# Building one-hots for sixteen columns in one comparison, and scattering 150 columns instead of 200, in a graph network's sorting stage

### What does this kernel compute?

```python
def graph_conv(x, row, col, etype, W):
    N, C = x.shape
    idx = row * N_EDGE_TYPE + etype
    gathered = x[col]
    s = jax.ops.segment_sum(gathered, idx, num_segments=N * N_EDGE_TYPE)
    cnt = jax.ops.segment_sum(jnp.ones((col.shape[0],), x.dtype), idx, num_segments=N * N_EDGE_TYPE)
    col_data = s / jnp.maximum(cnt, 1.0)[:, None]
    return col_data.reshape(N, N_EDGE_TYPE * C) @ W
...
edge_index = jnp.stack([src, dst])
x = _layernorm(x + _L0_gnn_ref(x, ..., edge_index, edge_type_7, batch0), axis=-1)
x = _layernorm(x + _L1_gnn_ref(x, edge_index, ...), axis=-1)
```

### Which lines change?

The number of columns that TensorE places grows from 8 to 10 of every 16 (250 in all), and GpSimd scatters the other 150. Instead of one comparison for each column and one-hot, VectorE compares a ramp, in which every value stands 16 times in a row, with the keys of 16 columns at once. The one-hot of one column then has its elements 16 values of two bytes (10 values for the lanes) apart: TensorE reads nodes and bins with that step, ScalarE the lanes. The chunks stay one comparison for each column. There are two buffers of 16 columns instead of rings, keys in fp16, and 4 instead of 5 feature buffers. ScalarE makes the ramp in the stage before.

```diff
--- before.py
+++ after.py
@@ -37,7 +37,8 @@
 EXTRA = 48
 TROWS = BLOCKS * P
 TCODE = 4096
-SLOTS8 = 8
+SLOTS10 = 10
+SCATTERED = [c for c in range(COLS) if c % STEP >= SLOTS10]
 BOTH = 32 + BLOCKS
 UNITS = [(g, k) for g in range(-(-BLOCKS // 4)) for k in range(CH // P)]
 ACCW = CH + 2 * HEADS
@@ -156,11 +157,13 @@
         self.n_i, self.n, self.first, self.first_edge = sb("n_i", [BOTH, 1], INT32), sb("n", [BOTH, 1]), sb("first", [BOTH, 1]), sb("first_edge", [BOTH, 1])
         self.starts = sb("starts", [32, CHUNKS + EXTRA])
 
-    def buffers(self, nc, ctx, name, slots=STEP):
+    def buffers(self, nc, ctx, name, slots=STEP, lanes=True):
 
         def sb(n, shape, dt=FP32):
             return ctx.enter_context(nc.sbuf_tensor(name + n, shape, dt))
-        self.lanes, self.highs, self.lows = (sb(n, [P, slots, P], FP16) for n in ("lanes", "highs", "lows"))
+        self.highs, self.lows = (sb(n, [P, slots, P], FP16) for n in ("highs", "lows"))
+        if lanes:
+            self.lanes = sb("lanes", [P, slots, P], FP16)
         self.chunks = sb("chunks", [P, slots, CHUNKS], FP16)
         self.p_hi, self.p_lo = (ctx.enter_context(nc.psum_tensor(name + n, [P, 512], FP32)) for n in ("p_hi", "p_lo"))
 
@@ -281,6 +284,7 @@
         step(v.tensor_scalar(tj, ti, P - 1, None, ALU.bitwise_and))
         step(v.tensor_scalar(ti, ti, 7, None, ALU.arith_shift_right))
         v.tensor_copy(lane, tj)
+        v.tensor_copy(S.lane_h[:, :], tj)
         step(v.tensor_copy(chunk, ti))
         step(v.scalar_tensor_tensor(pos, lane, float(CHUNKS), chunk, ALU.mult, ALU.add))
         step(v.tensor_copy(S.dest[:, :], pos))
@@ -297,12 +301,14 @@
         v.tensor_scalar(self.lanes[:, slot, :], S.col_h[:, 0:P], self.lane[:, e], None, ALU.is_equal)
         return v.tensor_scalar(self.chunks[:, slot, :], S.col_h[:, :], self.chunk[:, e], None, ALU.is_equal)
 
-    def scale_column(self, act, n, slot, c):
+    def scale_column(self, act, n, slot, c, lanes=None):
 
         e = bass.ds(c, 1)
         act.wait_ge(self.spread, n + 1)
-        act.mul(self.highs[:, slot, :], self.lanes[:, slot, :], self.hi[:, e])
-        act.mul(self.lows[:, slot, :], self.lanes[:, slot, :], self.lo[:, e]).then_inc(self.scaled, 1)
+        if lanes is None:
+            lanes = self.lanes[:, slot, :]
+        act.mul(self.highs[:, slot, :], lanes, self.hi[:, e])
+        act.mul(self.lows[:, slot, :], lanes, self.lo[:, e]).then_inc(self.scaled, 1)
 
     def move_column(self, pe, slot):
 
@@ -523,6 +529,8 @@
                     load_nodes(act, g)
                 act.wait_ge(cleared, 1)
                 load_nodes(act, 6)
+                act.wait_ge(shaped, 1)
+                act.copy(S.ramp[:, :, :], S.col_h[:, 0:BINS + 1].unsqueeze(2).to_broadcast([P, BINS + 1, STEP]))
                 for unit in range(len(UNITS)):
                     N.keep(act, unit)
                 N.take_root(act, S)
@@ -972,7 +980,8 @@
     PART = STEP // NQ
     W = TYPES * CH
     acted, made, out = (sem(name + n) for n in ("acted", "made", "out"))
-    stored = [sem(f"{name}stored{n}") for n in range(U)]
+    NY = 4
+    stored = [sem(f"{name}stored{n}") for n in range(NY)]
     with ExitStack() as ctx:
         def sb(n, shape, dt=FP32):
             return ctx.enter_context(nc.sbuf_tensor(name + n, shape, dt))
@@ -980,12 +989,14 @@
         def pb(n):
             return ctx.enter_context(nc.psum_tensor(name + n, [P, 512], FP32))
         ht = [sb(f"ht{n}", [P, KC, U * P]) for n in range(2)]
-        y = [sb(f"y{n}", [P, W]) for n in range(U)]
+        y = [sb(f"y{n}", [P, W]) for n in range(NY)]
         p_y = [pb(f"py{n}") for n in range(NQ)]
         if move:
             E, counts, sorted_codes, scattered_i = move
-            E.buffers(nc, ctx, name, SLOTS8)
-            nodes, bins = sb("nodes", [P, STEP, P], FP16), sb("bins", [P, STEP, BINS + 1], FP16)
+            E.buffers(nc, ctx, name, SLOTS10, False)
+            nodes = [sb(f"nodes{n}", [P, P, STEP], FP16) for n in range(2)]
+            bins = [sb(f"bins{n}", [P, BINS + 1, STEP], FP16) for n in range(2)]
+            lanes = [sb(f"lanes{n}", [P, P, SLOTS10], FP16) for n in range(2)]
             p_bins = pb("bins_p")
             marked, binned, scattered, brought = (sem(name + n) for n in ("marked", "binned", "scattered", "brought"))
         if rank:
@@ -997,18 +1008,18 @@
             def _(sp):
                 for b in range(BLOCKS):
                     sp.wait_ge(out, (b + 1) * NQ)
-                    sp.dma_start(out_rows[b * P:(b + 1) * P, :, :], y[b % U][:, :].rearrange("p (t c) -> p t c", t=TYPES)).then_inc(stored[b % U], 16)
+                    sp.dma_start(out_rows[b * P:(b + 1) * P, :, :], y[b % NY][:, :].rearrange("p (t c) -> p t c", t=TYPES)).then_inc(stored[b % NY], 16)
                 if move:
-                    sp.wait_ge(scattered, 16 * (COLS // 2))
+                    sp.wait_ge(scattered, 16 * len(SCATTERED))
                     sp.dma_start(scattered_i[:, :], sorted_codes.rearrange("(p c) a -> p (c a)", c=CHUNKS)).then_inc(brought, 16)
                     sp.wait_ge(brought, 16)
-                for u in range(U):
-                    sp.wait_ge(stored[u], 16 * (BLOCKS // U))
+                for u in range(NY):
+                    sp.wait_ge(stored[u], 16 * len(range(u, BLOCKS, NY)))
 
             if move:
                 @block.gpsimd
                 def _(pool):
-                    for c in range(1, COLS, 2):
+                    for c in SCATTERED:
                         pool.indirect_dma_start(sorted_codes, bass.IndirectOffsetOnAxis(ap=S.dest[0:ROWS, c:c + 1], axis=0),
                                                 S.code_i[0:ROWS, c:c + 1], None).then_inc(scattered, 16)
 
@@ -1023,14 +1034,14 @@
                     if b % U == 0 and b + U < BLOCKS:
                         act.wait_ge(made, b * NQ)
                         silu(b // U + 1)
-                    if b >= U:
-                        act.wait_ge(stored[b % U], 16 * (b // U))
+                    if b >= NY:
+                        act.wait_ge(stored[b % NY], 16 * (b // NY))
                     for q, (a, n) in enumerate(QUARTS):
                         if move:
-                            for m in range((b * STEP + q * PART) // 2, (b * STEP + (q + 1) * PART) // 2):
-                                E.scale_column(act, m, m % SLOTS8, 2 * m)
+                            for u in range(q * PART, min((q + 1) * PART, SLOTS10)):
+                                E.scale_column(act, b * SLOTS10 + u, u, b * STEP + u, lanes[b % 2][:, :, u])
                         act.wait_ge(made, b * NQ + (q + 1))
-                        act.copy(y[b % U][:, a:a + n], p_y[q][:, 0:n]).then_inc(out, 1)
+                        act.copy(y[b % NY][:, a:a + n], p_y[q][:, 0:n]).then_inc(out, 1)
 
             @block.tensor
             def _(pe):
@@ -1051,11 +1062,11 @@
                         ins.then_inc(made, 1)
                         if move:
                             for c in range(b * STEP + q * PART, b * STEP + (q + 1) * PART):
-                                pe.wait_ge(marked, c + 1)
-                                pe.matmul(p_bins[:, 0:BINS], nodes[:, c % STEP, :], bins[:, c % STEP, 0:BINS], start=False, stop=False).then_inc(binned, 1)
-                                if c % 2 == 0:
-                                    pe.wait_ge(E.scaled, c // 2 + 1)
-                                    E.move_column(pe, c // 2 % SLOTS8).then_inc(E.moved, 1)
+                                pe.wait_ge(marked, b + 1)
+                                pe.matmul(p_bins[:, 0:BINS], nodes[b % 2][:, :, c % STEP], bins[b % 2][:, 0:BINS, c % STEP], start=False, stop=False).then_inc(binned, 1)
+                                if c % STEP < SLOTS10:
+                                    pe.wait_ge(E.scaled, b * SLOTS10 + c % STEP + 1)
+                                    E.move_column(pe, c % STEP).then_inc(E.moved, 1)
                 if move:
                     pe.matmul(p_bins[:, 0:BINS], S.zeros[:, 0:P], S.zeros[:, 0:BINS], start=False, stop=True)
                     E.open_sums(pe, S, False).then_inc(E.moved, 1)
@@ -1063,16 +1074,22 @@
             @block.vector
             def _(v):
                 if move:
-                    for c in range(COLS):
-                        if c >= STEP:
-                            v.wait_ge(binned, c - STEP + 1)
-                        v.tensor_scalar(nodes[:, c % STEP, :], S.col_h[:, 0:P], S.key_lane[:, c:c + 1], None, ALU.is_equal)
-                        v.tensor_scalar(bins[:, c % STEP, :], S.col_h[:, 0:BINS + 1], S.key_bin[:, c:c + 1], None, ALU.is_equal).then_inc(marked, 1)
-                        if c % 2 == 0:
-                            if c // 2 >= SLOTS8:
-                                v.wait_ge(E.moved, c // 2 - SLOTS8 + 1)
-                            E.spread_column(v, S, c, c // 2 % SLOTS8).then_inc(E.spread, 1)
-                    v.wait_ge(E.moved, COLS // 2 + 1)
```

(19 more changed lines are left out.)

### What does the profiler show before the change?

One profiled execution on the slowest core, in us unless ns is written; L12 is line 12 of the kernel. 1 busy time (PEld: TensorE's weight loads), 2 busy tenths in 40 slices (PEclk: granted clock), 3 DMA queues, 4 the chain that ended last, 5 costly groups with the idle time before them and its releaser, 6 DMA issues. The chain is left out here.

```text
span 3088.2 us, 44663 instructions
## 1 busy us (share of the span) xinstructions
PE 2281.3 (74%) x9522; PEld 1442.7 (47%) x9522; DVE 2200.4 (71%) x6906; ACT 1325.5 (43%) x3162; POOL 1919.9 (62%) x1881
## 2 busy tenths in 40 slices
PE   6999256676668978777873588888883688888870
PEld 3555134443344543333331465566652466665650
DVE  7999168877766758888886366677767367776767
ACT  2676140000004355555553556556531655655621
POOL 1777677777760047777771277777761577777731
PEclk6999667888878999999996767878776677777775
DMA  2333133333343433333332344444440444444431
GB/s 76 95 88 97 28 86 104 105 105 104 105 99 119 151 118 103 104 103 103 103 103 23 110 125 127 123 132 131 133 82 17 140 123 130 129 121 130 122 52 43
DMA packets 158723, 316.02 MB, mean 102 GB/s; under 512 B 35721, under 2 KB 98674, under 8 KB 158578
## 3 DMA queue, kind: packets, MB, share of 16 engines
q0 software_dynamic: 86272, 221.95, 28.2%
q1 hardware_dynamic: 70538, 90.60, 8.6%
q10 hardware_dynamic: 1768, 1.83, 0.2%
HBM read 257.77 MB, written 56.25 MB: 102 GB/s over the span
## 5 line engine op out<-in xcount | busy, mean ns | idle before, releaser
L1448 POOL DMA_INDIRECT g_p_rows<-node_table,by_dst_take x832 | 847.8, 1019 | 433.2 <-issue 245.2
L852 POOL DMA_INDIRECT a_rows<-feature_table,by_src_take x832 | 800.9, 963 | 456.0 <-issue 232.7
L908 PE MATMUL a_bank<-a_rows,a_hots 128*128 128x256 f32 x1664 | 584.6, 455 | 197.3 <-DMA a_rows<-feature_table,by_src_take 110.3
L1652 PE MATMUL g_p_bank<-g_p_rows,g_p_hots 128*128 128x272 f32 x1664 | 658.3, 543 | 58.3 <-DVE g_p_rows L1486 37.3
L1477 DVE TENSOR_TENSOR acc<-acc,g_p_bank 128x272 f32 x832 | 358.6, 431 | 224.8 <-PE g_p_bank L1652 157.2
L908 PEld LDWEIGHTS a_bank<-a_rows,a_hots 128*128 128x128 f32 x1664 | 299.3, 214 | 440.4 <-issue 216.4
L1652 PEld LDWEIGHTS g_p_bank<-g_p_rows,g_p_hots 128*128 128x128 f32 x1664 | 394.4, 257 | 203.0 <-DVE acc L1477 88.1
L626 DVE TENSOR_TENSOR acc<-acc,a_bank 128x256 f32 x832 | 346.5, 416 | 96.3 <-PE a_bank L908 73.9
L603 DVE TENSOR_SCALAR a_hots<-col,by_src_local,weight 128x128 f32<-128x128 f32 x848 | 294.1, 349 | 98.9 <-PE a_bank L908 78.9
L1049 PE MATMUL f_py<-w_sb,f_ht 128*128 128x512 f32 (+1 forms) x800 | 324.6, 549 | 6.8 <-ACT f_ht L1019 6.8
L1012 POOL DMA_INDIRECT sorted_codes<-code_i,dest x200 | 239.4, 1197 | 137.6 <-issue 137.6
(11 more groups left out here) (377 smaller groups left out, 3351.8 us busy)
## 6 DMA issues: line engine op xcount, KB each, us to landing
feature_table<-f_y SPq DMA_DIRECT2D x50, 896.0 KB, 4.3
g_p_lists<-local_rows SPq DMA_DIRECT2D x52, 512.0 KB, 4.0
a_rows<-feature_table,by_src_take POOLq DMA_INDIRECT x832, 2.8
g_p_rows<-node_table,by_dst_take POOLq DMA_INDIRECT x832
node_table<-g_h SPq DMA_DIRECT2D x10, 660.0 KB, 3.4
w_sb<-in_L_gnn_conv_w SPq DMA_DIRECT2D x4, 896.0 KB, 8.7
sorted_codes<-code_i,dest POOLq DMA_INDIRECT x200
out<-x_sb SPq DMA_DIRECT2D x4, 640.0 KB
```

The source lines that it names most:

```text
L852: pool.indirect_dma_start(rows[:, c % RING, :], None, table, bass.IndirectOffsetOnAxis(ap=E.take[:, c:c + 1], axis=0)).then_inc(arrived[c ...
L908: pe.matmul(banks[u % len(banks)][:, 0:CH], hot[:, u % PAIR, :], rows[:, u, :], start=True, stop=True).then_inc(done, 1)
L1448: pool.indirect_dma_start(rows[:, c % SLOTS, 0:HROW], None, node_table, bass.IndirectOffsetOnAxis(ap=E.take[:, c:c + 1], axis=0)).then_inc ...
L1652: pe.matmul(banks[c % BANKS][:, 0:ACCW], hot[:, c % SLOTS, :], rows[:, c % SLOTS, :], start=True, stop=True).then_inc(summed, 1)
```

### How long did it take before?

| | |
|---|---|
| median of 3 runs | 3085.55 us |
| profiled execution | 3089.93 us, span 3088.2 us |
| PE, DVE, ACT, POOL busy over the span | 74%, 71%, 43%, 62% |
| the 200 scatters (L1012) | 239.4 us busy, 1197 ns each |
| bins products on TensorE (L1055) | 400, 79.6 us busy, 240 ns each |
| one-hots of nodes, bins, lanes, chunks on VectorE (L1069, L1070, L297, L298) | 400, 400, 200, 200; 288, 318, 299, 361 ns each |
| scaling by high and low part on ScalarE (L304, L305) | 200 each; 396 and 389 ns each |
| granted TensorE clock, 68 to 323 us and 323 to 378 us | 0.99 and 0.55 |

### What did the forecast say?

The prediction took GpSimd's scatters to bound the placing stage before the change and TensorE after it. From 3085.55 us it took 38 us gained and added 1 us for copies ahead of the stage: 3049 us, range 3040 to 3120.

### Faster or slower?

The kernel now needs 1.8% more time.

The kernel after the change takes 3144.6 us (median of 4 runs, 3142.38 to 3147.98), the kernel before, run beside it, 3086.64 us (3083.38 to 3094.91). The ratio is 1.0185, with a 95% interval from 1.0162 to 1.0207: slower by 58 us, where 3049 us was forecast, 37 us faster. The profiled execution has a span of 3146.2 us.

A forecast was written before the change was run, and what follows sets the result against it.

The forecast's parts named there:

- What bounded the stage: Placing stage: ends on GpSimd's 200 scatters at 377.61 us; with 150, last issued near 300, so TensorE sets the end.
- reading with a step was taken as free on TensorE: TensorE's placing loop: bins products assumed to stay at about 0.075 us each, so TensorE ends at 343 us.
- The likeliest case: Whole kernel: stepped reads free, decoding's add at about 345 us instead of 382.6, 38 us gained, 3049 us.
- The rival: TensorE's 400 bins products: fetched at a quarter of the rate, 0.3 us each, 90 us more, 3139 us; slower 0.25.
- ScalarE has room: ScalarE in the placing loop: scales a quarter more columns, busy for 175.38 of 255 us before, so no cost.
- The sum itself: TensorE's placing loop: fifty more placed columns add 50 x 2 x 0.175 = 17.5 us; decoding's add some 1.2 us later.
- All later stages only start sooner: Stages behind the placing stage: they only start sooner, so the 38 us gained there carries to the kernel's end.
- VectorE: right and without effect: VectorE in the placing loop: makes 16 columns in three long comparisons instead of 40 short ones and keeps up.

### Why was the prediction wrong?

- **What bounded the stage: right.** The forecast read that the placing stage ended on the 200 scatters of GpSimd, 52 us after TensorE, and that with 150 scatters TensorE would set the end. The last scatter was issued at 310.72 us (300 forecast, 377.61 before), and TensorE was the last, 120 us later, at 430.86.
- **The step that failed: reading with a step was taken as free on TensorE.** The likeliest case was set up with "if reading with a step is free". It isn't. The 400 products that count nodes and bins stream 175 values that the change laid 32 bytes apart, and each went from 0.075 us from start to start to between 0.30 and 0.315 us, on an engine that was busy for 254.75 of 255 us already. **This is the main cause of the slowdown: with the bins alone laid in a row again, the kernel took 3082.65 us instead of 3144.6 (3086.64 before).** The loop of 25 blocks had taken TensorE 325.7 - 68.3 = 257 us; with the change it took 430.9 - 62.5 = 368 us. With the bins in a row it took 364.6 - 61.6 = 303 us.
- **It is the streamed operand, not the loaded one.** The nodes, the other operand of the same products, are loaded as weights with the same step, and a load takes 145 ns instead of 98. With the nodes alone laid in a row a load took 99 ns, and the kernel 3148.03 us: nothing was gained. With bins and nodes both in a row it took 3082.34 us, with the bins alone 3082.65: beside unstepped bins the step of the nodes costs nothing either.
- **What the price of the step follows.** In a kernel with three steps side by side, the same product of 175 values took 0.29 us with a step of 16 bytes, 0.14 us with 8 and 0.078 us with 4. The Trainium skill says of this, in "Advanced Engine Details and Errata", section "SBUF Cachelines", that SBUF has lines of 16 bytes, that accesses which each go to another line are penalized, and that at least two hits on a line are needed to absorb the latency. The runs agree on the 16 bytes and on the penalty. They differ on the two hits: with two values to a line (the step of 8 bytes) the product still took twice its time, and four (the step of 4 bytes) made it free.
- **The rival was named, at nearly its size, and underweighted.** The forecast's strongest way to a slower kernel was a fetch at a quarter of the rate: 0.3 us a product, 90 us more, 3139 us. That came within 6 us of the measured 3144.6, and yet lay outside the range, whose top was 3120, with slower at 0.25. Its mechanism and its 90 us were right: with bins and lanes in a row the loop took 278 us, with the change 368. That the total came so near was partly luck. The 3049 us that it started from was 12 us too low (3060.69 measured with bins and lanes in a row), and in the profiled executions the loop of the change began 6 us earlier than that kernel's (62.5 against 68.5 us), which no term of the forecast foresaw. The rows that the forecast drew on show no streamed operand of TensorE with a step, and an engine with 0.25 us to spare in 255 has no room for an unmeasured read.
- **A second step that failed: "ScalarE has room".** It scales the lanes of the placed columns, now read 20 bytes apart. One scaling stood 0.42 us after the other instead of 0.29, and 500 of them make 65 us more. In the kernel with the change this cost nothing: TensorE was slower still, and its records show no wait for scaled lanes. It appeared once the bins were in a row, when TensorE waited for scaled lanes 60 times, 15.1 us in all, though ScalarE was busy for only 263 of the 303 us. With the lanes laid in a row as well, the kernel took 3060.69 us instead of 3082.65, and the loop 346.8 - 68.5 = 278 us instead of 303.
- **The sum itself, without the steps: right in kind, too large by ten us.** Two more placed columns a block were put at 17.5 us on TensorE. In the kernel with bins and lanes in a row (10 of 16 columns placed, 150 scattered, nodes still with a step) the loop grew from 257 to 278 us, 21 us. The gathers started at 360.1 instead of 391.6, a gain of 31.5 us where 38 was forecast, and 26.8 us was measured over the kernel. Of what was missing at the gathers, 3.5 us is the loop, and 3 us is that the scattered list is read back only behind the last store of features in SyncE's order: the read was issued at 346.82, just after TensorE's end, so VectorE turned to the list 4.3 us after the end and not the 1.2 us of the forecast. In the kernel before, the same read waited for the scatters.
- **"All later stages only start sooner": not quite.** In the profiled executions the kernel with bins and lanes in a row was 31.5 us ahead of the kernel before at the first gather and 27.1 us at the end; the kernel with the change was 51.6 us behind at the first gather, 52.6 us behind where the gathers from the node table start (1804.8 against 1752.2 us) and 58.0 us at the end. What takes these 4 to 6 us behind stages whose code is the same stays open; the executions of the kernel before differ by more among themselves (3078 to 3097 us).
- **VectorE: right and without effect.** Over the whole loop it was busy for 163 us instead of 241, and waited for TensorE. The share of its work that the change took away never lay on the path.

### What carries over to other kernels?

Before a layout is chosen for the engine that writes it, ask who reads it: here 16 columns beside one another spared VectorE 78 us of work that did not set the end of the stage, and cost the full TensorE 4 times the time for each of 400 products. A streamed operand needs its values close: in fp16 a step of 4 bytes was free, 8 bytes doubled and 16 or 32 bytes quadrupled the time, while a step of 32 bytes on the side of the weights hid behind other matmuls. With the steps taken out of bins and lanes, the kernel that has TensorE place the 50 columns was 27 us faster than the kernel before; no run shows the moved columns alone, without the new nodes layout and buffers. Where a change moves the end to another engine, add everything new that this engine has to bear, and price what no row has measured on the side of the slower outcome.

### What did the runs show that was not expected?

- The price of the step ends at 16 bytes: 0.29 us at 16 and 0.30 to 0.315 at 32 bytes, with 175 fp16 values streamed.
- ScalarE pays less for it: 128 fp16 values read 20 bytes apart took it 0.42 us from start to start instead of 0.29, so 0.13 us / 128 = 1.0 ns more a value, against 1.2 to 1.4 ns more on TensorE (0.215 to 0.24 us over 175 values).
- The matmul right after a bins product read with a step was a little longer, 0.36 us instead of 0.34, and the one behind it started 0.20 us after it instead of 0.17.
- In the stage ahead of the loop the granted clock of TensorE rose from 0.5 to 1.0 (1.2 to 2.4 GHz) at about 42 us in the kernel with the change and not before 60 us in the kernel before, though both had run the same matmuls since 25 us; the loop began 5.8 us earlier (62.5 against 68.3 us). The later the rise, the later the loop: with bins and nodes in a row the rise came at about 38 us and the loop began at 61.1, with the bins in a row at 40 and 61.6, with the three steps at 47 and 64.5, with the nodes in a row at 49 and 65.5, and with bins and lanes in a row it did not come ahead of the loop, which began at 68.5. What sets that moment was not tried.
- Between the starts of two scatters stood 1.57 us before, (310.72 - 60.28) / 149 = 1.68 us with the change and (330.26 - 66.34) / 149 = 1.77 us with bins and lanes in a row. The last scatter still came 16 us ahead of TensorE's end there (346.75), so it cost nothing; why the scatters slowed is open.
